# Second expert layer's norm, turning and router products moved into the routed experts' second loop, joined with two other changes

**Profiler page.** The page is one execution under the profiler, slowest core; times in us unless marked ns, Lnnn a source line. Parts: engine busy times, 40 slices in busy tenths (PEclk is TensorE's granted clock), DMA queues, the critical chain, the costliest instruction groups (busy, mean ns, idle before and its releaser), DMA issues. The chain is left out here.

```text
span 1197.7 us, 25333 instructions; the slowest of 8 cores (1177.8 to 1197.7 us)
## 1 busy us (share of the span) xinstructions
PE 899.3 (75%) x10156; PEld 755.2 (63%) x10156; DVE 737.7 (62%) x2051; ACT 397.4 (33%) x908; POOL 266.7 (22%) x287
## 2 busy tenths in 40 slices
PE   5568868239994567877878899977597988964548
PEld 1346658139994355755665799966465878944537
DVE  3648866503343399975997399857658952127763
ACT  2347862112221233432221654423155333221012
POOL 1333442130003564440001044422302210000000
PEclk9689999559998698988995999978698986975558
DMA  8360000530004800000000000000000023000000
GB/s 216 77 213 4 4 3 31 194 119 21 21 21 124 261 19 3 2 2 1 1 1 1 1 2 2 1 1 1 1 1 1 1 106 158 1 1 4 5 0 7
DMA packets 23834, 48.80 MB, mean 41 GB/s; under 512 B 7665, under 2 KB 18982, under 8 KB 22918
## 3 DMA queue, kind: packets, MB, share of 16 engines
q1 hardware_dynamic: 22182, 44.04, 11.8%
q0 software_dynamic: 1536, 3.15, 0.8%
HBM read 40.10 MB, written 7.08 MB: 39 GB/s over the span
## 5 line engine op out<-in xcount | busy, mean ns | idle before, releaser
L592 PE MATMUL psum<-f_xt_slot,f_slot_w 128*128 128x128 f32 x552 | 67.3, 280 | 0.0
L592 PEld LDWEIGHTS psum<-f_xt_slot,f_slot_w 128*128 128x128 f32 x552 | 65.3, 197 | 0.5 <-ACT f_xt_slot L623 0.5
L658 DVE TENSOR_TENSOR f_y<-psum,f0b_w 128x192 f32<-128x192 f32 x23 | 8.2, 357 | 68.0 <-PE psum L604 68.0
L604 PE MATMUL psum<-f_slot_w,f_hidden 128*128 128x192 f32 x276 | 48.5, 326 | 0.0
L838 DVE BATCH_NORM_STATS2 bn_stats<-residual 128x6 f32<-128x192 f32 x100 | 35.8, 359 | 14.1 <-POOL residual L1128 11.1
L604 PEld LDWEIGHTS psum<-f_slot_w,f_hidden 128*128 128x128 f32 x276 | 44.4, 190 | 0.0
L346 PE MATMUL psum<-f_xt,f_w 128*128 128x256 f32 x168 | 43.8, 412 | 0.5 <-PEq L1028 0.5
L1122 POOL DMA_INDIRECT taken_rows<-routed_y,token_row x16 | 16.0, 1000 | 126.0 <-POOLq L552 123.3
L1368 PE MATMUL psum<-f_xt,f_wqk 128*128 128x128 f32 (+1 forms) x256 | 37.5, 298 | 3.9 <-DVE f_probs_blocks L1486 3.9
L1177 PE MATMUL psum<-a_w,a_xt 128*128 128x384 f32 (+1 forms) x128 | 40.2, 464 | 0.0
L645 DVE COPY f_slot_w<-f0a_w 128x1536 f32 x23 | 21.8, 954 | 29.5 <-PE psum L592 28.8
(11 more groups left out here) (516 smaller groups left out, 2552.1 us busy)
## 6 DMA issues: line engine op xcount, KB each, us to landing
f0a_w<-in_f0a_w SPq DMA_DIRECT2D x1, 6144.0 KB, 23.1
f0b_w<-in_f0b_w SPq DMA_DIRECT2D x1, 5376.0 KB, 19.3
f_w<-in_f_w SPq DMA_DIRECT2D x1, 4096.0 KB, 18.5
tok_x<-in_tok_x SPq DMA_DIRECT2D x4, 896.0 KB, 14.2
f2late_w<-in_f2late_w SPq DMA_DIRECT2D x1, 3072.0 KB, 11.6
routed_x<-tok_zeros SPq DMA_DIRECT2D x1, 2208.0 KB, 19.9
routed_y<-f_y SPq DMA_DIRECT2D x23, 96.0 KB, 1.6
a_w<-in_a_w SPq DMA_DIRECT2D x3, 576.0 KB, 5.3
```

Of the source, the lines that this page charges most:

```text
L592: last = pe.matmul(ps[:, 2 + 2 * (s % 2) + f // HALF, f % HALF * P:(f % HALF + 1) * P], w1s[:, s % RING, c, f * P:(f + 1) * P], XT[:, s % ...
L604: last = pe.matmul(ps[:, 6 + s % 2, 0:D], hid[:, s % 2, f * P:(f + 1) * P], w2s[:, s % RING, f, :], start=(f == 0), stop=(f == NF - 1))
```

**Old kernel.**

| what | value |
|---|---|
| profiled execution | 1199.45 us, span 1197.7 us |
| TensorE matmul busy | 899.3 us (75%) |
| VectorE busy | 737.7 us (62%) |
| ScalarE busy | 397.4 us (33%) |
| GpSimd busy | 266.7 us (22%) |
| granted TensorE clock, cores | 0.845 to 0.859 |
| rotary attention, first to last work | 376.99 to about 545 us |
| memory read, first matmul | 648.91 us |
| memory read, last addition | 802.40 us |
| router stage of second expert layer, first transfer | 977.51 us |
| its scores copied by VectorE | 999.13 us |

**Task.**

```python
h = h + _L1_attn_ref(_layernorm(h), ...)   # rotary attention, 12 heads of 16, softmax
h = h + _L1_ffn_ref(_layernorm(h), ...)    # causal mixture of three heads
h = h + _L2_attn_ref(_layernorm(h), ...)   # memory read, reasoning, routed experts
h = h + _L2_ffn_ref(_layernorm(h), ...)    # 8 experts of 512, top 2, balanced
...
# in _L2_attn_ref: memory read
raw = (1.0 - p)[..., None] * (ov_re * ov_re + ov_im * ov_im) + p[..., None] / d
attn = raw / (raw.sum(axis=-1, keepdims=True) + 1e-08)
gates = jax.nn.softmax(concat @ gate_w.T + gate_b, axis=-1)
combined = jnp.einsum('bhnD,bnh->bnD', out_h, gates)
...
# in _L2_attn_ref: routed experts, the last part
x = jax.nn.gelu(x * eg + ebt, approximate=False)
y = jnp.einsum('bnkE,kDE->bnkD', x, ew2) + eb2
route = jnp.einsum('bnkD,bnk->bnD', y, rg)
...
# _L2_ffn_ref: router
logits = flat @ router_w.T
probs = jax.nn.softmax(logits, axis=-1)
importance = probs.sum(axis=0)
```

**Patch.** Three things are joined. In the routed experts' second loop the norm, turn and router product of the second expert layer's tiles are run at lags 5, 7 and 8; the stage of its own goes. Part of the second product's weights is loaded earlier, and the product of the loads' sum comes behind the first expert products. In the memory read the fold of the weights moves into the causal mixture before it, the roots are taken on GpSimd by a power, the two thin products are turned round so that the weights are small, and the division of the gates comes last. In rotary attention the ring of fetched rows has 6 places in place of 4, one block turn on VectorE and four copies on ScalarE replace four turns on VectorE, roots go to GpSimd, and weights of later stages are fetched later.

```diff
@@ experts
             def _(pe):
-                router.tensor(pe)
...
                     for e in range(E):
                         if e + 1 < E:
                             first(e + 1)
+                        if g == 0 and e == 0:
+                            router.tensor(pe)
                         second(e)
@@ moe
-        route_tiles(k, tag, W[:, :, :], xt, alongside)
+        if ahead is None:
+            xt, W = sb("xt", [P, NC, OWN * P]), sb("weights", [P, k.T, E])
+            route_tiles(k, tag, W[:, :, :], xt)
+        else:
+            xt, W = ahead.xt, ahead.W
@@ roots by GpSimd, in place of ScalarE's Sqrt and a reciprocal
+        pool.tensor_tensor(k.rstd[:, four], k.rstd[:, four], k.half[:, 0:4], ALU.pow).then_inc(self.ready.sem, 1)
@@ RouteAhead
+    TURN_BANK, SCORE_BANK = 0, 4
+    KEPT = 5
+    def fetch_kept(self, sp):
+        sp.dma_start(self.w2_kept, self.k.dram["f2late_w2"][:, 0:self.KEPT]).then_inc(self.kept_loaded.sem, 16)
+    def normalise(self, dve, t):
+        dve.wait_ge(self.roots.ready.sem, self.roots.ready.after(t // 4 + 1))
+        if t >= 2:
+            dve.wait_ge(self.x_turned.sem, self.x_turned.after(t - 1))
+        dve.tensor_scalar(self.XN[:, t % 2, :], k.H[:, t, :], k.mv[:, t, 0:1], k.rstd[:, t:t + 1], ALU.subtract, ALU.mult).then_inc(self.xn_ready.sem, 1)
+    def turn(self, pe, t):
+        pe.wait_ge(self.xn_ready.sem, self.xn_ready.after(t + 1))
+        if t >= 1:
+            pe.wait_ge(self.xt_ready.sem, self.xt_ready.after(t))
+        for c in range(NC):
+            last = pe.transpose(self.k.ps[0:C, self.TURN_BANK, c * P:(c + 1) * P], self.XN[:, t % 2, c * C:(c + 1) * C], self.k.ident[:, :])
+        last.then_inc(self.x_turned.sem, 1)
+    def spread(self, act, t):
+        act.wait_ge(self.x_turned.sem, self.x_turned.after(t + 1))
...
+        act.copy(self.turned(t, C), self.k.ps[0:C, self.TURN_BANK, 0:NC * P].rearrange("p (c n) -> p c n", c=NC)).then_inc(self.xt_ready.sem, 1)
+    def score(self, pe, t):
+        pe.wait_ge(self.xt_ready.sem, self.xt_ready.after(t + 1))
...
+        for c in range(NC):
+            last = pe.matmul(self.k.ps[:, self.SCORE_BANK, self.E * t:self.E * t + self.E], self.turned(t, P)[:, c, :], self.router[:, c, :],
+                             start=(c == 0), stop=(c == NC - 1))
+        last.then_inc(self.scored.sem, 1)
@@ routed_experts, second loop: TensorE, ScalarE, VectorE, GpSimd
-            in_stages(k, (0, turn_weighed), (1, second))
+            in_stages(k, (0, turn_weighed), (1, second), (7, lambda t: ahead.turn(pe, t)), (8, lambda t: ahead.score(pe, t)))
...
+            in_stages(k, (0, spread_weighed), (0, lambda t: gelu(t + len(AHEAD)) if t + len(AHEAD) < T else None),
+                      (7, lambda t: ahead.spread(act, t)))
...
+            in_stages(k, (0, lambda t: normalise(t + len(AHEAD) + 1) if t + len(AHEAD) + 1 < T else None), (0, add),
+                      (5, lambda t: ahead.normalise(dve, t)))
+            ahead.keep(dve)
...
+            in_stages(k, (0, weigh), (3, by_fours(lambda g: ahead.roots.group(pool, g))))
@@ rotary_attention
+                sp.wait_ge(rows_added.sem, rows_added.after(T - 4))
                 for tag in ("f1", "a2", "f2"):
                     k.fetch(sp, tag)
...
+                for t in range(6):
+                    take(t)
...
-                    for b in range(B):
-                        rows = slice(32 * b, 32 * b + 32)
-                        last = dve.transpose(PB[rows, t % 2, :, rows], SC[rows, t % 3, :, :])
+                    dve.transpose(PC[:, t % 2, :, :].rearrange("p h n -> p (h n)"), SC[:, t % 3, :, :].rearrange("p h n -> p (h n)")).then_inc(probs_turned.sem, 1)
...
+                def place(t):
...
+                    for b in range(B):
+                        rows = slice(32 * b, 32 * b + 32)
+                        last = act.copy(PB[rows, t % 2, :, rows], PC[rows, t % 2, :, :])
@@ causal_mixture
-                in_stages(k, (2, scores), (0, queries_and_keys), (1, lambda t: keep_busy(k, pe, 5, 4) if t == 0 else None), (6, project), (5, values))
+                in_stages(k, (2, scores), (0, queries_and_keys), (1, lambda t: fold.fold(pe) if t == 0 else None), (6, project), (5, values))
@@ memory_read
-            keep_busy(k, pe, 0, 4)
-            k.arrived(pe, "a2")
-            for n in range(4):
-                for c in range(NC):
-                    pe.matmul(ps[:, 2 + n // 2, (n % 2) * D:(n % 2 + 1) * D], w["vt"][:, c, n, :], w["wout"][:, c, :], start=(c == 0), stop=(c == NC - 1))
...
-                    pe.matmul(ps[:, 3, 2 * g:2 * g + 2], SQ[:, t % 2, g, :], w["pair"][:, :], start=True, stop=True)
+                    for b in range(P // 32):
+                        rows = slice(32 * b, 32 * b + 32)
+                        pe.matmul(ps[rows, 3, 0:32], w["pick"][:, g, :], SQ[:, t % 2, g, rows], start=(g == 0), stop=(g == NG - 1))
...
-                    last = pe.matmul(ps[:, 5, 0:QH], ATT[:, t % 2, n, :], VG[:, n, :], start=(n == 0), stop=(n == 3))
+                    for b in range(P // 32):
+                        rows = slice(32 * b, 32 * b + 32)
+                        last = pe.matmul(ps[rows, 5, 0:32], VG[:, n, :], ATT[:, t % 2, n, rows], start=(n == 0), stop=(n == 3))
```

More of the change, by code:

```diff
@@ L312, in finished, with experts @@
                 s.passed(1)
-def experts(k, E, F, xt, w1, w2, W, func, router, tag, w1_up=None):
+def experts(k, E, F, xt, w1, W, func, router, tag, w1_up=None, alongside=(), ahead=None):
     nc, ps = k.nc, k.ps
@@ L330, in experts @@
     ring = 4 // per_chunk
+    w2 = (lambda e: k.w[tag]["w2"][:, e]) if ahead is None else ahead.w2
     with ExitStack() as mem:
@@ L335, in experts, with _ @@
         with nc.Block() as block:
+            @block.sync
+            def _(sp):
+                if ahead is not None:
+                    ahead.fetch_rest(sp)
+                for other in alongside:
+                    k.fetch(sp, other)
             @block.tensor
             def _(pe):
-                router.tensor(pe)
                 for g in range(G):
@@ L350, in second @@
                     def second(e):
+                        if ahead is not None and e == ahead.KEPT:
+                            pe.wait_ge(ahead.rest_loaded.sem, ahead.rest_loaded.after(16))
                         pe.wait_ge(hidden_ready.sem, g * (E * NF) + hidden_ready.after((e + 1) * NF))
@@ L362, in _ @@
                     first(0)
+                    if ahead is not None:
+                        pe.wait_ge(ahead.kept_loaded.sem, ahead.kept_loaded.after(16))
                     k.arrived(pe, tag)
@@ L873, in finished, with __init__, group, power @@
             s.passed(T // 4)
+class InverseRoots:
+    def __init__(self, k, name):
+        self.k = k
+        self.stats_ready, self.var_ready, self.ready = k.landing(f"{name}_stats_ready"), k.landing(f"{name}_var_ready"), k.landing(f"{name}_rstd_ready")
+    def group(self, pool, g):
+        k, four = self.k, slice(4 * g, 4 * g + 4)
+        pool.wait_ge(self.stats_ready.sem, self.stats_ready.after(g + 1))
+        pool.tensor_scalar(k.rstd[:, four], k.mv[:, four, 1], EPS, None, ALU.add).then_inc(self.var_ready.sem, 1)
+        pool.wait_ge(self.var_ready.sem, self.var_ready.after(g + 1))
+        pool.tensor_tensor(k.rstd[:, four], k.rstd[:, four], k.half[:, 0:4], ALU.pow).then_inc(self.ready.sem, 1)
+    def finished(self):
+        for s in (self.stats_ready, self.var_ready, self.ready):
+            s.passed(T // 4)
+class PowerNorm(GroupNorm):
+    def power(self, pool, g):
+        pool.wait_ge(self.var_ready.sem, self.var_ready.after(g + 1))
+        r = self.k.rstd[:, 4 * g:4 * g + 4]
+        pool.tensor_tensor(r, r, self.k.half[:, 0:4], ALU.pow).then_inc(self.ready.sem, 1)
+    def finished(self):
+        for s in (self.var_ready, self.ready):
+            s.passed(T // 4)
 def by_fours(stage):
@@ L1092, in rotary_attention @@
         QK, QKT = sb("qk", [P, 2 * HEADS, HP]), sb("qk_t", [P, 2, 2 * HEADS, HP])
-        PB = sb("probs_blocks", [P, 2, HEADS, P])
-        V, SC = sb("v", [P, 5, HEADS, HP]), sb("scores", [P, 3, HEADS, 32])
+        PB, PC = sb("probs_blocks", [P, 2, HEADS, P]), sb("probs_t", [P, 2, HEADS, 32])
+        V, SC = sb("v", [P, 6, HEADS, HP]), sb("scores", [P, 3, HEADS, 32])
         top, total = sb("top", [P, HEADS]), sb("total", [P, 2, HEADS])
         OT = sb("o_t", [P, 2, 3, P])
-        norm = GroupNorm(k, "a")
-        taken = [k.landing(f"rows_taken{n}") for n in range(4)]
+        norm = PowerNorm(k, "a")
+        taken = [k.landing(f"rows_taken{n}") for n in range(RING_ROWS)]
         rows_added = k.count("a_rows_added")
@@ L1118, in take @@
                 def take(t):
[L1119 to L1123, removed]
+                    n = t % RING_ROWS
+                    if t >= RING_ROWS:
+                        pool.wait_ge(rows_added.sem, rows_added.after(t - RING_ROWS + 1))
```

(84 more changed lines are left out.)

299 lines of the change are left out of this document (192 added, 107 removed).

**Outcome.** Faster: a run takes 5.1% less time than it did.

The changed kernel takes 1148.53 us (median of four runs, 1146.72 to 1191.51); the ratio to the kernel before is 0.949, with a 95% interval of 0.934 to 0.964. Some executions show the cores of one die or of both at a lower clock, take some per cent longer and are left out of the ratio, which is why the medians alone (1236.74 us before beside these runs) would tell another story. The interval is this wide because it rests on two runs of the kernel before, 1201.13 and 1217.07 us. On the two chips of the experiments the kernel before took 1199.12 and 1196.75 us; against these, 1148.53 us would be a ratio of 0.958 to 0.960. So the ratios of the experiments are to be compared with that estimate and with each other, not with 0.949. The profiled span goes from 1197.7 to 1146.0 us, by 51.7 us.

A forecast was written before the change was run, and what follows sets the result against it. Stages add up, each bound by its loop's fullest engine: VectorE in rotary attention, TensorE in the memory read. Gains of 25 + 18 + 9 = 52 us take about 1201 to 1150 us; predicted 1152 us, range 1125 to 1182.

The forecast's parts named there:

- forecast 25 us: Rotary attention: 20 us from fewer VectorE turns plus 5 us from earlier fetches and roots without table loads.
- over 16 tiles that is 27 us at most; I take 20: Rotary attention: one turn for four takes 1.7 us per tile off VectorE; cut to 20 as GpSimd and TensorE come close.
- The other 5 us: Rotary attention: six fetches issued ahead and roots without table loads save 5 us.
- forecast 22 us less in it and 4 more in the mixture: Memory read: start and main loop get shorter, while the fold costs the causal mixture 4 us; net 18 us.
- 10 forecast: Memory read, ahead of its first main product: fold, norm's start and filler matmuls go, about 10 us of 28.
- the 12 us forecast for them: Memory read's main loop, TensorE without gap: the two thin products turned round save 12 us in all.
- The term of 0.8 us per tile: Memory read's main loop: turning round halves a product of 1.06 us and a like one, about 0.8 us per tile.
- forecast 9 us: Second expert layer's router stage of 25.6 us: net 9 us saved after leftover arithmetic, tail and loop growth.
- The terms for the loop and for what stands ahead of the first expert product: Routed experts: loop grows 0.4 to 0.8 us for some ten tiles, 6 us; router arithmetic and tail stay before expert products.
- The tail: Routed experts' end: norm, turn and product of the last four tiles follow the loop, about 9 us.
- the forecast had left 2 us: Ahead of the first expert product: about 5 us of router arithmetic stay, of which early expert products hide 3.
- The way to the other side: Routed and rotary loops: in-order waits make both 2 us per tile longer, giving 1225 us; slower by over 2%: 0.02.

**Why the prediction was right in its sum and off in two of its parts.**

The time was forecast at 1152 us with a range of 1125 to 1182, from a gain of 52 us; the kernel takes 1148.53 us and its profiled span fell by 51.7 us. The cause is three gains that add up: in the memory read and the mixture ahead of it 21.3 us net, in rotary attention 14.1 us, in the second expert layer's router work 13.5 us; stretches that weren't argued about give the other 2.8 us. These are the slowest, profiled cores; the medians of all eight cores are 17.9, 18.6 and 13.1 us. With rotary attention of before put back the kernel took 1163.3 us, with the router stage put back 1158.2 us, with only the memory read's two thin products put back 1158.4 us. That the sum came out so closely is partly luck: too much was forecast for rotary attention and too little for the router work and, on the profiled cores, for the memory read, and these errors cancelled. The sum as written also rounds up a little: 1201 less 52 is 1149 us.

**Rotary attention: forecast 25 us, measured 14.1, and 18.6 by the medians.** The step that was mis-sized is "over 16 tiles that is 27 us at most; I take 20" for the three turns that leave VectorE. With the four turns put back alone the stage grew from 160.2 to 169.7 us, so the term is 9.5 us, and 12.4 us by the medians. VectorE was the bound before: in the middle of that loop, from 424 to 480 us, it waited 0.7 us in all. The one turn that is left took 0.52 us where the four took 2.26, so 1.7 us per tile did leave VectorE. But the tile holds 6.1 us of TensorE's products, so of a tile of 7.4 us only about 1.3 of the 1.7 us could be had before TensorE took over. And before the change only six of the 15 steps from tile to tile took 7.4 us or more; the first seven took 2.7 to 6.6 us. A gain per tile of the full loop was multiplied by all 16 tiles.

The other 5 us, for fetches issued ahead and roots without table loads, came in size: the first turned tile stands 16.2 us behind the stage ahead and not 21.8 us. The cause was the forecast one only in part. With all the late weights fetched at the stage's start, as before the change, and everything else as changed, that tile stood at 20.7 us (18.3 by the medians of eight cores, beside 22.2 before and 16.3 after). So much of this term comes from the weights that no longer load beside the fetched rows, which the forecast had not named.

What the forecast had left out is that the change also puts the fetch of later weights into the middle of this loop. There TensorE stood still for 3.06 and 2.80 us, its clock fell, and two tiles took 9.0 and 10.7 us. With the 4 MB of expert weights fetched later, the stage fell by 6.2 us, and the kernel took 1142.0 us. With all these weights fetched at the stage's start it fell by 3.1 us, and by 1.5 us in the medians.

**Memory read: forecast 22 us less in it and 4 more in the mixture, measured 23.4 and 2.1, and 20.4 and 2.5 by the medians.** The way to the first main product fell from 29.7 to 19.9 us (10 forecast); fold, filler matmuls and the norm's start are gone from it, and no run put them back one by one. In the loop TensorE had no gap (busy for all of a tile's 6.93 us), so shorter products shorten the tile: 0.95 and 1.06 us became 0.46 each, and the tile 6.93 us became 6.03. With the products alone put back the tile was at 6.96 us again and the loop 10.7 us longer, although VectorE kept its shorter chain; of the 12 us forecast for them the products gave 10.7. The term of 0.8 us per tile was low for what it describes, as half of 0.95 and 1.06 us is 1.0 us; the tile fell by 0.90. The Trainium skill, TensorEngine Tiling (Array Packing), section When to Use Tiling, advises to swap the stationary and streaming operands and to tile the columns where the right side's free dimension is small; by that rule, the trace agrees, with 0.46 for 0.95 and 1.06 us.

**Router work: forecast 9 us, measured 13.5.** The terms for the loop and for what stands ahead of the first expert product were too pessimistic. The tail was sized well: from the last product of the routed experts to the copy of the scores it is 8.5 us (9 forecast). The loop grew by 4.3 us, not 6; in its middle a tile went from 3.93 to 4.15 us, though TensorE's added turns and products are 0.93 us in it. VectorE's added norm takes 0.36 us alone but up to 1.27 us where it starts together with GpSimd's multiplication:

```profile
907.97 1.27 DVE L1106 TENSOR_SCALAR f_xn<-residual,mean_var,rstd 128x192 f32<-128x192 f32 x1
907.98 1.15 POOL L3199 TENSOR_TENSOR a_weighed<-a_x,a_rg 128x576 f32<-128x576 f32 x1 [2.45 <-ACT a_x L3088]
```

Most of that was there before: the three VectorE operations that stood beside GpSimd's took 2.02 us together, and 1.06 us after the change. And moving the loads' sum behind the first expert products left 0.6 us between scores and first product where 4.0 us had been; the forecast had left 2 us. The stretch also holds 1.3 us between the last product and the stage's first instruction, which the forecast did not count. With this part undone alone, loop and stretch changed by 4.2 and 17.8 us the other way, so it leans on neither of the other parts.

**The way to the other side**, both loops 2 us per tile longer from waits in order, did not come: the second routed loop grew by 4.3 us in all. Rotary attention did show two long tiles, but they went with the late transfer and not with the order.

The last 137 us run unchanged code, yet were 3.3 us shorter in the profiled core than before. That is the choice of core: over the eight cores of the kernel before this stretch takes 136.3 to 140.6 us with a median of 137.7, over those of the changed kernel 136.7 to 137.7 us with a median of 137.3.

**What to carry to other kernels.**

When work leaves the fullest engine of a loop, take the gain only down to the next engine's busy time per tile, here 6.1 us of TensorE below 7.4 us of VectorE, and count only the tiles that run at the full loop's pace. When TensorE has no gap and a product has a thin moving side, give it the thin side as weights and put four of them side by side. Compare stages over all cores where a difference is a few us: here rotary attention's gain reads 14.1 us on the two slowest cores and 18.6 us by the medians. A late fetch is a change of its own: look at what runs while it lands, and put a large transfer whose data isn't needed soon where it stands in no full loop's way.

**What the hardware showed that was not expected.**

A large transfer can hold up TensorE though TensorE waits for none of its data: 3.06 and 2.80 us without a releaser while weights landed at 330 and 395 GB/s, and 5.1 to 8.8 us in all per core, against 0.9 to 3.1 us with the 4 MB taken out. Both waits of the profiled core ended 1.4 to 1.5 us behind the end of a 16 KB packet of the instruction queue, and all 99 waits of this kind of 0.8 us and more, on the eight cores of the changed kernel and of five variants of it, ended 1.2 to 1.6 us behind one. This points at TensorE's own instructions coming late; no run tried it apart. In the kernel before, the same weights loaded at the stage's start, and no core shows such a wait of 0.8 us or more.

A short VectorE operation can last as long as GpSimd's beside it. Timeline of the kernel after:

```profile
713.31 1.27 POOL L2524 TENSOR_TENSOR a_attn<-a_overlap 128x512 f32<-128x512 f32 x1 [2.30 <-ACT a_overlap L2642]
713.37 1.23 DVE L2701 SCALAR_TENSOR_TENSOR a_alpha<-a_lengths,a_inverse_rest 128x8 f32<-128x8 f32 x1
```

The same operation, run ahead of GpSimd's, took 0.17 us in the kernel with the thin products put back:

```profile
712.58 0.17 DVE L2697 SCALAR_TENSOR_TENSOR a_alpha<-a_lengths,a_inverse_rest 128x8 f32<-128x8 f32 x1
```

Beside GpSimd's it ends with that one, at 714.60 and 714.58 us; ahead of it, it does not wait, as GpSimd's started only at 713.45 us there. The Trainium skill, SBUF — State Buffer, section SBUF: two separate sides, calls the pair of ports that VectorE and GpSimd share an exclusive lock, held for a whole instruction; by that rule, the trace agrees, as 8 elements per partition waited the 1.2 us out.
